# A two-layer graph transformer on one core: another order of TensorE's edge step, and four PSUM banks for the scatter in layer 0

**Trace summary.** One profiled execution on the slowest core, in us unless ns is written; L12 is line 12 of the kernel. 1 busy time (PEld: TensorE's weight loads), 2 busy tenths in 40 slices (PEclk: granted clock), 3 DMA queues, 4 the chain that ended last, 5 costly groups with the idle time before them and its releaser, 6 DMA issues. The chain is left out here.

```text
span 2803.2 us, 34524 instructions
## 1 busy us (share of the span) xinstructions
PE 1882.8 (67%) x8587; PEld 1368.2 (49%) x8588; DVE 1502.8 (54%) x4156; ACT 567.1 (20%) x1454; POOL 1287.0 (46%) x1406
## 2 busy tenths in 40 slices
PE   0795667667662449999992089668888886045980
PEld 0464445455451437666762045456666665044660
DVE  4446787777778143333333334776777776534221
ACT  0431222212120201111110133122222221131220
POOL 0326776776673001111113642576777775212435
PEclk9997898998896559999996599889999998555555
DMA  2003333333330531111112211333333332125333
GB/s 80 28 27 102 103 92 88 94 86 94 85 93 13 180 129 32 32 34 34 32 32 74 57 38 45 107 102 91 93 95 96 88 103 76 48 68 137 93 82 92
DMA packets 120926, 215.27 MB, mean 77 GB/s; under 512 B 27471, under 2 KB 85191, under 8 KB 120558
## 3 DMA queue, kind: packets, MB, share of 16 engines
q0 software_dynamic: 55248, 139.51, 19.0%
q1 hardware_dynamic: 65566, 74.44, 8.5%
HBM read 179.21 MB, written 34.58 MB: 76 GB/s over the span
## 5 line engine op out<-in xcount | busy, mean ns | idle before, releaser
L721 POOL DMA_INDIRECT b_got<-source_rows,win_src x832 | 870.6, 1046 | 393.3 <-issue 217.1
L757 PE MATMUL b_ps_m<-b_got,b_hot 128*128 128x264 f32 (+1 forms) x1664 | 532.6, 449 | 339.3 <-DVE b_got L843 260.9
L757 PEld LDWEIGHTS b_ps_m<-b_got,b_hot 128*128 128x128 f32 x1664 | 322.3, 212 | 453.8 <-DVE b_got L843 312.7
L853 DVE TENSOR_TENSOR l_acc<-l_acc,b_ps_m 125x264 f32 (+1 forms) x832 | 351.9, 423 | 79.9 <-issue 58.0
L762 ACT CAST b_hot_t<-b_ps_t 128x512 bf16<-128x512 f32 x208 | 121.9, 586 | 965.0 <-PE b_ps_t L735 965.0
L843 DVE TENSOR_TENSOR b_got<-b_got 128x1024 f32<-128x1024 f32 x208 | 253.2, 1217 | 0.0
L1887 POOL COPY x_idx<-f_token 128x1 int32 (+1 forms) x115 | 21.1, 183 | 420.1 <-PE x_ps_x L1945 320.4
L1953 PE MATMUL x_ps_h<-f_w,x_xt 128*128 x448 | 203.2, 596 | 0.6 <-ACT x_xt L2000 0.6
L1971 PE MATMUL x_ps_y<-f_w,x_ht 128*128 x896 | 202.8, 379 | 1.1 <-DVE x_ht L2024 1.1
L2031 DVE TENSOR_TENSOR x_y<-x_ps_y,f_b 128x256 f32<-128x256 f32 x56 | 23.8, 424 | 301.5 <-PE x_ps_y L1971 301.5
L830 DVE TENSOR_REDUCE b_dst_sum<-b_ps_d 128x64 f32<-128x192 f32 (+1 forms) x208 | 63.9, 307 | 223.2 <-PE b_ps_d L746 223.2
(11 more groups left out here) (297 smaller groups left out, 3093.6 us busy)
## 6 DMA issues: line engine op xcount, KB each, us to landing
f_w<-in_L_ffn_W SPq DMA_DIRECT2D x16, 1024.0 KB, 12.5
results<-x_y SPq DMA_DIRECT2D x112, 128.0 KB, 1.7
b_got<-source_rows,win_src POOLq DMA_INDIRECT x832, 2.8
f_b<-in_L_ffn_b SPq DMA_DIRECT2D x1, 4096.0 KB, 21.3
normed_rows<-g_xs SPq DMA_DIRECT2D x10, 375.0 KB
source_rows<-p_row SPq DMA_DIRECT2D x25, 132.8 KB
source_rows<-p_row SPq DMA_DIRECT2D x25, 128.9 KB
x<-in_x SPq DMA_DIRECT2D x1, 3125.0 KB
```

Of the source, the lines that this page charges most:

```text
L721: pool.indirect_dma_start(out=self.got[:, r, j, :], out_offset=None, in_=self.rows, in_offset=bass.IndirectOffsetOnAxis(ap=src[:, j:j + 1] ...
L757: pe.matmul(self.ps_m[:, n % 3, 0:wide], self.hot[:, g % 4, j, :], self.got[:, g % self.ring, j, 0:wide], start=True, stop=True).then_inc( ...
L853: dve.tensor_tensor(at, at, self.ps_m[0:P, n % 3:n % 3 + 1, 0:D + self.heads], ALU.add).then_inc(self.added, 1)
```

**Starting point.**

| | before |
|---|---|
| median of 3 runs | 2812.56 us |
| profiled execution: its own time, span | 2804.92 us, 2803.2 us |
| busy share of the span: PE, DVE, ACT, POOL | 67%, 54%, 20%, 46% |
| mean granted TensorE clock | 0.83 |
| gathers `b_got`, both layers | 832, mean 1046 ns |
| weighing on VectorE (L843) | 208, mean 1217 ns |

**Computes.**

```python
# graph attention (layer 1 also has an edge from each node to itself, and 4 heads)
e = leaky_relu(a_src[src] + a_dst[dst], 0.2)
e_exp = exp(e - segment_max(e, dst)[dst])
alpha = e_exp / (segment_sum(e_exp, dst)[dst] + 1e-16)
out = segment_sum(h[src] * alpha[:, :, None], dst)
# mixer
kv = einsum('nshd,nshm->nhmd', k, v);  z = 1 / (einsum('nlhd,nhd->nlh', q, ksum) + EPS)
x1 = layer_norm(einsum('nlhd,nhmd,nlh->nlhm', q, kv, z) + x)
y = gelu(x1 @ W1 + b1) @ W2 + b2;  result = layer_norm(y + x1)
```

**Modification.** In both layers TensorE's step changes its order: the product for `ps_d` of group g+2 comes first, then the scatter of group g, then the transposes of group g+3 (before, of g+2), then the mixer. `hot` gets a fifth buffer, the marks are made one group earlier, and ScalarE copies the transposed marks after the exponents, one group further ahead. In layer 0 the scatter gets four PSUM banks instead of three and runs its four products in one go, and the mixer has two banks instead of three. In layer 1 both keep three banks, and the fourth product stays behind the mixer.

```diff
-        self.hot = m.sb("hot", [128, 4, GW, 128])
+        self.hot = m.sb("hot", [128, 5, GW, 128])
...
-        self.ps_m = m.ps("ps_m", [128, 3, 512])
+        self.sums = 3 if self_loops else GW
+        self.ps_m = m.ps("ps_m", [128, self.sums, 512])
...
-            if n >= 3:
-                pe.wait_ge(self.added, n - 2)
-            pe.matmul(self.ps_m[:, n % 3, 0:wide], ...
+            if n >= self.sums:
+                pe.wait_ge(self.added, n - self.sums + 1)
+            pe.matmul(self.ps_m[:, n % self.sums, 0:wide], ...
...
         def _(pe):
...
             edges.turn_hot(pe, 1)
             edges.spread_dst(pe, 1)
+            edges.turn_hot(pe, 2)
             for g in range(NG):
                 if g + 2 < NG:
-                    edges.turn_hot(pe, g + 2)
-                edges.scatter(pe, g, range(3))
-                if g + 2 < NG:
                     edges.spread_dst(pe, g + 2)
+                edges.scatter(pe, g, range(edges.sums))
+                if g + 3 < NG:
+                    edges.turn_hot(pe, g + 3)
                 mix.on_tensor(pe, g)
-                edges.scatter(pe, g, [3])
+                edges.scatter(pe, g, range(edges.sums, GW))
...
         def _(act):
...
             edges.take_hot_t(act, 1)
+            edges.take_hot_t(act, 2)
             edges.raise_logits(act, 0)
             for g in range(NG):
-                if g + 2 < NG:
-                    edges.take_hot_t(act, g + 2)
                 if g + 1 < NG:
                     edges.raise_logits(act, g + 1)
+                if g + 3 < NG:
+                    edges.take_hot_t(act, g + 3)
                 mix.on_scalar(act, g)
...
         def _(dve):
...
             edges.mark(dve, 2)
+            edges.mark(dve, 3)
...
-                if g + 3 < NG:
-                    edges.mark(dve, g + 3)
+                if g + 4 < NG:
+                    edges.mark(dve, g + 4)
...
 class Mix:
...
-        self.banks = m.ps("banks", [128, 3, 512])
+        self.banks = m.ps("banks", [128, self.BANKS, 512])
...
-        if n >= 3:
-            pe.wait_ge(self.free[n % 3], n // 3)
+        if n >= self.BANKS:
+            pe.wait_ge(self.free[n % self.BANKS], n // self.BANKS)
...
 class MixGelu(Mix):
-    PERIOD, LENGTH = 18, 32
+    PERIOD, LENGTH, BANKS = 18, 32, 2
...
 class MixConcat(Mix):
-    PERIOD, LENGTH = 16, 40
+    PERIOD, LENGTH, BANKS = 16, 40, 3
```

More of the change, by code:

```diff
@@ L734, in turn_hot @@
         for j in range(GW):
-            last = pe.transpose(self.ps_t[:, j, :], self.hot[:, g % 4, j, :], self.c["ident"][:])
+            last = pe.transpose(self.ps_t[:, j, :], self.hot[:, g % 5, j, :], self.c["ident"][:])
         last.then_inc(self.hot_turned, 1)
@@ L754, in scatter @@
             n = g * GW + j
-            if n >= 3:
-                pe.wait_ge(self.added, n - 2)
-            pe.matmul(self.ps_m[:, n % 3, 0:wide], self.hot[:, g % 4, j, :], self.got[:, g % self.ring, j, 0:wide],
+            if n >= self.sums:
+                pe.wait_ge(self.added, n - self.sums + 1)
+            pe.matmul(self.ps_m[:, n % self.sums, 0:wide], self.hot[:, g % 5, j, :], self.got[:, g % self.ring, j, 0:wide],
                       start=True, stop=True).then_inc(self.scattered, 1)
@@ L815, in mark @@
         full = [128, GW, 128]
-        dve.tensor_tensor(self.hot[:, g % 4, :, :], self.c["count"][:, 0:128].unsqueeze(1).to_broadcast(full),
+        dve.tensor_tensor(self.hot[:, g % 5, :, :], self.c["count"][:, 0:128].unsqueeze(1).to_broadcast(full),
                           self.column("dst", g).unsqueeze(2).to_broadcast(full), ALU.is_equal).then_inc(self.hot_ready, 1)
@@ L852, in add @@
         dve.wait_ge(self.scattered, n + 1)
-        dve.tensor_tensor(at, at, self.ps_m[0:P, n % 3:n % 3 + 1, 0:D + self.heads], ALU.add).then_inc(self.added, 1)
+        dve.tensor_tensor(at, at, self.ps_m[0:P, n % self.sums:n % self.sums + 1, 0:D + self.heads], ALU.add).then_inc(self.added, 1)
 def edges_beside_mix(nc, edges, mix):
@@ L878, in _ @@
             edges.turn_hot(pe, 0)
-            edges.turn_most(pe, mix.banks[:, 2, :], mix.banks[:, 1, :])
+            edges.turn_most(pe, mix.banks[:, 0, :], mix.banks[:, 1, :])
             edges.spread_dst(pe, 0)
@@ L908, in _ @@
             edges.mark(dve, 1)
-            edges.bound(dve, mix.banks[:, 2, :], mix.banks[:, 1, :])
+            edges.bound(dve, mix.banks[:, 0, :], mix.banks[:, 1, :])
             mix.make_kv(dve)
             edges.mark(dve, 2)
+            edges.mark(dve, 3)
             edges.weigh_own(dve)
@@ L1051, in __init__ @@
         self.kv_block = m.sb("kv_block", [128, KD, 132])
-        self.banks = m.ps("banks", [128, 3, 512])
-        self.free = [m.sem(f"free{b}") for b in range(3)]
+        self.banks = m.ps("banks", [128, self.BANKS, 512])
+        self.free = [m.sem(f"free{b}") for b in range(self.BANKS)]
         self.cleared, self.kv_ready, self.loaded = m.sem("cleared"), m.sem("kv_ready"), m.sem("loaded")
@@ L1071, in claim @@
         n = self.order[i, use]
-        if n >= 3:
-            pe.wait_ge(self.free[n % 3], n // 3)
-        return self.banks[:, n % 3, :]
+        if n >= self.BANKS:
+            pe.wait_ge(self.free[n % self.BANKS], n // self.BANKS)
+        return self.banks[:, n % self.BANKS, :]
     def bank(self, i, *use):
-        return self.banks[:, self.order[i, use] % 3, :]
+        return self.banks[:, self.order[i, use] % self.BANKS, :]
     def release(self, ins, i, *use):
-        ins.then_inc(self.free[self.order[i, use] % 3], 1)
+        ins.then_inc(self.free[self.order[i, use] % self.BANKS], 1)
     def wait_released(self, eng, i, *use):
         n = self.order[i, use]
-        eng.wait_ge(self.free[n % 3], n // 3 + 1)
+        eng.wait_ge(self.free[n % self.BANKS], n // self.BANKS + 1)
     def make_kv(self, dve):
```

**Outcome.** The kernel needs nearly the same time, 0.39% more.

| | before | after |
|---|---|---|
| median of 20 runs | 2810.37 us | 2817.98 us |
| ratio, with its 95% interval | 1 | 1.0039 (1.0021 to 1.0057) |
| profiled execution: time, span | 2804.92, 2803.2 us | 2815.97, 2814.2 us |
| mean granted TensorE clock | 0.83 | 0.81 |
| layer 0 edge stage, first to last weighing | 636.3 us | 611.7 us |

The kernel became slightly slower. The edge stages are measured here from the start of the first `weigh` to the start of the last, in one profiled execution each. Layer 0 gained 24.6 us and layer 1 lost 32.5 us; the difference, 7.9 us, is most of the 11.0 us between the two spans.

What follows compares the result with a forecast made beforehand. GpSimd's issuing of gathers was taken as the bound, allowing 58 us off in layer 0 and 47 in layer 1 over 104 steps each; 43 and 26 us were taken, 69 off 2812.6, giving 2743 us, range 2700 to 2792.

Steps and rivals of the forecast that it cites:

- The wait for `ps_d` would end: Both layers, beside the mixer: VectorE's idle time before its ps_d reduction, 91.2 and 79.1 us, should go.
- VectorE's loop through TensorE is open: Without that wait, VectorE alone could run at about 4.99 us a step in layer 0 and 4.81 in layer 1.
- The limit by the gathers itself: GpSimd can lose only its scatter wait, 0.56 us a step in layer 0, 0.45 in layer 1: 58 and 47 us.
- Three quarters of one limit and a little over half of the other: Shares of the gather bounds taken as gain: 43 us of 58 in layer 0, 26 us of 47 in layer 1.
- Two mixer banks in layer 0 are released before the next claim: Layer 0's two mixer banks come free in time; one reason given for taking 43 us there.
- The strongest way to the other side: ScalarE's later copy delays bank releases; TensorE waits 1.2 us in 100 of 208 steps, 120 us, 2863 us; slower 0.08.

**Why the prediction was wrong.**

The forecast was 2743 us, 69 us off, 43 of them in layer 0's edge stage and 26 in layer 1's; measured were 2817.98 us against 2810.37, ratio 1.0039 (1.0021 to 1.0057). From first to last weighing layer 0 gained 24.6 us and layer 1 lost 32.5. The main cause is two losses that the new order brought, one for each layer, of 44 and 59.5 us by the runs that took them away:

- **Layer 1: ScalarE hands over the mixer's results and banks too late.** ScalarE's copy of the transposed marks stands ahead of its mixer piece, and the transposes that it waits for now stand behind TensorE's scatter. So ScalarE idled, 4.62 us in the step looked at, while TensorE (17.9 us in all between 1790 and 2340 us) and VectorE (54.5 us) waited for the mixer's banks and results that it held back; the kernel before had no such waits. With ScalarE's mixer piece alone moved ahead of that copy, layer 1's edge stage took 569.5 us instead of 629.0, against 596.5 before the change, and the kernel 2752.84 us.
- **Layer 0: a longer loop, and TensorE at its lower clock in it.** The mixer runs in cycles of 18 steps, and in five of these VectorE takes attention and output products of the mixer; these are called heavy here, and most of the others (7 to 17) light. There the fourth scatter product and the four transposes now stand ahead of the mixer's products. The heavy steps went from 6.93 to 9.74 us, at a granted clock of 0.66 in three of the four cycles looked at, where it had been 0.86 to 1.00. With eight extra 128x128 products a step, whose result nobody reads and which only fill TensorE's wait, the clock there was 1.00, the steps took 7.21 us and the stage 567.6 us instead of 611.7; the kernel took 2767.29 us. With the fourth product alone put back behind the mixer, the stage took 570.7 us.

With both cures, ScalarE's order and the extra products, the kernel took 2719.19 us, ratio 0.9675 to the kernel before.

Point by point:

- *The wait for `ps_d` would end.* Right for VectorE: 91.2 us of 500 in layer 0 and 79.1 in layer 1 fell to 0.3 and 0.0. That its inputs are a step old is only half true: in layer 0 TensorE now waited 24.0 us in 44 of the steps for ScalarE's copy ahead of that product.
- *With that wait gone, VectorE's loop through TensorE is open, and the steps run down towards what GpSimd's gathers allow, 58 us off in layer 0 and 47 in layer 1.* This is the step that failed. It followed one dependence of VectorE on TensorE and took its mean wait as time to be had in every step. In the heavy steps VectorE also takes the mixer's product, from the end of the same burst, and the transposes and the fourth product now stand ahead of it. The wait for the mixer's output product, 9.9 us of 500 before, became 90.9 us: 1.67 us a time where the new kernel ran at full clock, 4.60 us at the lower one. In layer 1 the same step failed by what stands behind ScalarE's copy, above.
- *The limit by the gathers itself*, 6.10 less 0.56, or 5.54 us a step in layer 0, came out well: with the extra products 359 gathers, four a step, ran between 300 and 800 us, which is 5.57 us a step, and GpSimd's wait for the scatter was down to 9.9 us. The whole stage then took 68.7 us less than before, more than the 58, because outside those 500 us its steps had been slower than 6.10 us.
- *Three quarters of one limit and a little over half of the other, 43 and 26 us.* These shares were not worked out from any wait; the heavy steps had to be followed one by one. That layer 1 gained 27.0 us on the kernel before once ScalarE's order was changed is luck for the 26: with the extra products as well, it gained 19.7.
- *Two mixer banks in layer 0 are released before the next claim.* Right: TensorE waited for none of them, and layer 0 took the same 570.7 and 570.8 us with two mixer banks and with three, once the fourth product stood behind the mixer in both.
- *The strongest way to the other side: bank releases on ScalarE behind its copy, 1.2 us a time in 100 of 208 steps, 120 us.* The mechanism was right in part, and with 8% for a slower kernel it had too small a chance. In layer 1 TensorE waited for banks 16 times, 1.1 us each; VectorE's waits for ScalarE's results, which the prediction did not name, were three times as much. With ScalarE's order changed, layer 1 gained 59.5 us and layer 0 nothing (618.6 against 611.7 us).
- *The clock* was not in the forecast at all, although the page of the kernel before shows it between 0.7 and 0.9 in slices of these stages.

At full clock the new order has no gain in the heavy steps: two of them in the new kernel ran at 1.00 and took 7.29 us each, against 6.85 and 6.82 us for the same two before, and with the fourth product put back five took 33.7 us against 33.2 and 33.4 before. Three things are left open: what makes the clock fall in one cycle and not in another, how much of layer 1's 59.5 us came by way of the clock (0.90 in the new kernel, 0.94 with ScalarE's order changed), and what a mixer piece ahead of the scatter would do, which wasn't tried.

**What to carry to other kernels.**

When a wait is taken off an engine in an in-order program, look for the next thing in the same step that this engine takes from the same producer: if it comes from the end of the same burst, the wait can just move there, and a total of idle time over a stage says nothing of it. When the work that a copy waits for is moved back, ask what stands behind that copy on its own engine, results and buffer releases above all. Where TensorE waits in each turn of a loop, read the granted clock of exactly those steps; work put into its wait can shorten the loop, as it did here.

**What the runs showed of the hardware that was not expected.**

The same loop ran at either level of the clock. In the new kernel the five heavy steps (those in which VectorE takes mixer products) took 50.4 to 50.6 us at 0.66 in three cycles running, with waits of 2.5 to 3.4 us before the scatter; in the cycle ahead of these, two such steps ran at 1.00 with waits of 3.02 and 2.96 us. With the fourth product behind the mixer, the same 132 matmul records took 33.7 us at 1.00 in two cycles and 39.9 and 40.3 us at 0.83 in the other two, in one execution. Eight more products a step, put into that wait, held the clock at 1.00 in all four cycles and made those five steps 14 us shorter. The Trainium skill, page "TensorE: Matmul & The Clock Gate", section "What's actually happening", says that the slow clock is the state of rest and that activity lifts it; these runs agree, 0.66 without the extra products and 1.00 with them.

GpSimd's gathers set a floor only when none have been saved up: in the new kernel the last light steps of a cycle ran at 3.82 to 3.87 us, and VectorE waited only 3.5 us for gathers between 300 and 800 us; with the extra products the same steps took 4.97 to 5.09 us, and VectorE waited 26.7 us. That the slow heavy steps had let the gathers run ahead is the likely reason, but no run varied it alone.
